# Node scores inside the projection, and both samples projected before the attention, in a graph network kernel

**Profile.** The page is one execution under the profiler, slowest core; times in us unless marked ns, Lnnn a source line. Parts: engine busy times, 40 slices in busy tenths (PEclk is TensorE's granted clock), DMA queues, the critical chain, the costliest instruction groups (busy, mean ns, idle before and its releaser), DMA issues.

```text
span 149.9 us, 2721 instructions; the slowest of 8 cores (147.3 to 149.9 us)
## 1 busy us (share of the span) xinstructions
PE 120.1 (80%) x922; PEld 86.2 (58%) x922; DVE 103.9 (69%) x298; ACT 79.1 (53%) x137; POOL 55.4 (37%) x102
## 2 busy tenths in 40 slices
PE   7702999999999998688866489999989999984500
PEld 7301888789778898265846355556555757533300
DVE  0004325975998877959795827899899789888682
ACT  3003113255443998325664499878699787822200
POOL 7991000003000633058353043040133462778673
PEclk9995556999999999999999999999999999999855
DMA  4379960000000000000545000077000000010011
GB/s 88 97 238 297 340 198 20 4 2 0 0 0 4 0 0 2 0 0 16 161 108 143 3 4 0 2 207 215 7 0 0 0 4 0 0 57 18 0 37 35
DMA packets 6511, 8.65 MB, mean 58 GB/s; under 512 B 864, under 2 KB 5344, under 8 KB 6240
## 3 DMA queue, kind: packets, MB, share of 16 engines
q1 hardware_dynamic: 5744, 7.54, 16.8%
q0 software_dynamic: 192, 0.52, 1.2%
q10 hardware_dynamic: 560, 0.40, 1.1%
HBM read 4.79 MB, written 0.52 MB: 35 GB/s over the span
## 4 chain that ended last, share of the span: by engine, by line
DVE 16%; PE 14%; POOL 9%; issue 8%; DMA 3%; ACT 3%; SPq 1%; POOLq 1%; DVEq 0%
PE sc L1612 5%; DVE probs L1185 5%; PE side L1625 4%; POOL rstd L512 4%; DMA Ks<-att 3%; DVE stat L1130 3%; ACT probs L720 2%; POOL var L507 2%; PE sc L1610 2%; DVE y1n L1141 2%; DVE mv L1134 1%; PE side L1579 1%; DVE attn L1163 1%; PE side L1432 1%; DVE low L1017 1%
## 5 line engine op out<-in xcount | busy, mean ns | idle before, releaser
L1612 PE MATMUL sc<-Qs,Ks 99*128 99x256 bf16 x128 | 23.3, 274 | 0.7 <-ACT probs L720 0.4
L1185 DVE TENSOR_TENSOR probs<-sc,neg_heads 128x1024 f32<-128x1024 f32 x18 | 21.4, 1219 | 2.8 <-PE sc L1612 2.7
L720 ACT ACTIVATE probs<-probs 128x1024 f32<-128x1024 f32 x18 | 18.8, 1056 | 3.7 <-DVE probs L1185 3.6
L1625 PE MATMUL side<-probs,v 128*32 128x256 f32 x256 | 17.1, 385 | 0.2 <-ACT probs L720 0.2
L1610 PE MATMUL sc<-neg_heads,ident_bf 128*128 128x256 bf16 x56 | 13.1, 274 | 3.8 <-DMA Ks<-att 3.4
L1612 PEld LDWEIGHTS sc<-Qs,Ks 99*128 99x128 bf16 x128 | 11.6, 98 | 6.8 <-DVE probs L1185 2.2
L720 ACT ACTIVATE probs<-sc 128x1024 f32<-128x1024 f32 x14 | 13.7, 1016 | 3.0 <-PE sc L1612 3.0
L512 POOL TENSOR_TENSOR rstd<-var,minus_half 128x1 f32<-128x1 f32 (+2 forms) x20 | 13.4, 671 | 1.6
L457 POOL TENSOR_TENSOR pos<-pos,neg 128x512 f32<-128x512 f32 x3 | 4.0, 1317 | 25.4 <-ACT neg L652 25.4
L1512 PE MATMUL side<-h,att 128*128 128x257 f32 x56 | 12.9, 381 | 0.0
L507 POOL TENSOR_SCALAR var<-mv 128x1 f32<-128x1 f32 (+2 forms) x20 | 4.9, 247 | 21.1 <-DVE mv L1134 20.7
(11 more groups left out here) (195 smaller groups left out, 261.5 us busy)
## 6 DMA issues: line engine op xcount, KB each, us to landing
Ks<-att SPq DMA_DIRECT2D x10, 128.0 KB, 2.4
Qs<-att SPq DMA_DIRECT2D x10, 128.0 KB, 3.4
probs<-in_adj_cols_dram SPq DMA_DIRECT2D x1, 1024.0 KB, 13.9
probs<-in_adj_rows_dram SPq DMA_DIRECT2D x1, 1024.0 KB, 16.6
xT<-in_x_cols_dram SPq DMA_DIRECT2D x2, 256.0 KB, 7.7
x_nat<-in_x_dram SPq DMA_DIRECT2D x2, 256.0 KB, 12.1
probs<-in_attention_rows_dram SPq DMA_DIRECT2D x1, 384.0 KB, 9.1
rows_b<-in_rows_dram SPq DMA_DIRECT2D x1, 320.0 KB, 13.4
```

Of the source, the lines that this page charges most:

```text
L720: nc.scalar.activation(probs[:, u % 2, e, :], src, ACT.Exp, scale=SCALE).then_inc(S["probs_ready"][s], 1)
L1185: nc.vector.tensor_tensor(probs[:, u % 2, e, :].rearrange("p (j i) -> p j i", i=HN), keys_of(sc[k % 2][:, :, :]), neg_heads[:, :, h * HN:( ...
L1612: last = nc.tensor.matmul(dst[:, j, :], Ks[s][:, g * GH + e, j * P:(j + 1) * P], Qs[s][:, g * GH + e, queries], start=not on_tensor(s, k), ...
L1625: last = nc.tensor.matmul(side(f"acc_{u}", s)[e * STRIP:(e + 1) * STRIP, 0:HN], v[s][:, j, g, e, :], probs[:, u % 2, e, j * HN:(j + 1) * H ...
```

**Timings so far.**

| what | value |
|---|---|
| three timed executions | 150.77, 150.39, 150.08 us, median 150.39 |
| span of the profiled execution (slowest core) | 149.9 us; the eight cores 147.3 to 149.9 |
| PE busy | 120.1 us (80%) |
| DVE (VectorE) busy | 103.9 us (69%) |
| ACT (ScalarE) busy | 79.1 us (53%) |
| POOL (GpSimd) busy | 55.4 us (37%) |
| DMA | 8.65 MB in 6511 packets |

**Task.**

```python
def _gat(inp, adj_mask, W, a):          # inp: (16, 512, 256) for the first one
    h = jnp.matmul(inp, W)
    F_ = h.shape[-1]
    f1 = jnp.matmul(h, a[:F_, 0])
    f2 = jnp.matmul(h, a[F_:, 0])
    e = jax.nn.leaky_relu(f1[:, :, None] + f2[:, None, :], 0.2)
    if adj_mask is not None:
        e = jnp.where(adj_mask[None, :, :] > 0, e, NEG_INF)
    att = jax.nn.softmax(e, axis=2)
    return jax.nn.elu(jnp.einsum('bij,bjf->bif', att, h))

def L0(x):                              # x: (16, 512, 128)
    out = relu(x @ mlp1_w + mlp1_b)     # 128 -> 256
    out = elu(_gat(relu(out), None, W_fc, a_fc)) + out
    out = relu(out @ mlp2_w + mlp2_b)   # 256 -> 128
    return relu(elu(_gat(relu(out), adj, W_hand, a_hand)) + out)

def L1(x):                              # 8 heads of 16 columns
    t = masked_softmax_attention(x @ w_qkv, adj)
    x = layernorm(x + t) * ln1_g + ln1_b
    return layernorm(x + relu(x @ w1 + b1) @ w2 + b2) * ln2_g + ln2_b

x = layernorm(x + L0(x))
x = layernorm(x + L1(x))
```

**Modification.** The bias columns are appended to `mlp1_w` by the host and arrive in the same load as `W1`. The attention vectors and the row parameters arrive as one row on one partition; products with a row of ones spread them over the partitions in PSUM, and ScalarE copies all but `a_fc` to SBUF. The score columns of `Wfc` go through the projection, whose products are now 258 columns wide; h and the scores share a tile, and the largest score is taken from it when all four tiles are copied. Both samples' hidden products and projections stand before the first attention product. Two relus go from ScalarE to VectorE, and the lists of all engines are reordered. PSUM banks are assigned anew for the head (not shown).

```diff
+        W1 = sb("W1", [P, H + HC + 4])
+        cols = W1[:, H:]
+        ones_row = sb("ones_row", [1, P])
...
-        h1 = each("h1", [P, T, H + 1])
+        h1 = each("h1", [P, T, 2 + H + 1])
...
+        wa_tmp = probs[:, 0, 1, 2 * P:2 * P + H]
+        row_in = probs[0:1, 0, 2:4, :].rearrange("p a c -> p (a c)")[:, 2 * C:2 * C + ROW_PARAMS]
...
+            def load_rows():
+
+                sp.dma_start(row_in[:, :], row_params.rearrange("(o n) -> o n", o=1)).then_inc(rows_loaded, 16)
...
             load_xT(0)
-            load_attention_rows()
+            load_rows()
             load_xT(1)
             load_adjacency()
             load_hand()
...
-                act.dma_start(W1[:, :], mlp1_w).then_inc(W1_loaded, 16)
+                act.dma_start(W1[:, :], mlp1_wc).then_inc(W1_loaded, 16)
                 act.dma_start(Wfc[:, :, 2:2 + H], W_fc.rearrange("(k p) n -> p k n", p=P)).then_inc(Wfc_loaded, 16)
-                act.dma_start(cols[:, :], columns).then_inc(cols_loaded, 16)
...
-                nc.scalar.copy(h1[s][:, t, 0:H], side(f"h1_{t}", s)[:, 0:H]
+                nc.scalar.copy(h1[s][:, t, 0:2 + H], side(f"h1_{t}", s)[:, 0:2 + H]
                                ).then_inc(S["h1_copied"][s], 1)
...
             def factors1(s):
 
-                act.wait_ge(S["f1_copied"][s], count("f1_copied", s))
+                act.wait_ge(S["h1_copied"][s], count("h1_copied", s, T))
                 act.wait_ge(S["arg1_ready"][s], count("arg1_ready", s, 3))
-                for i, column, scale in ((1, 1, 1.0), (2, 1, ALPHA), (0, 0, 1.0 - ALPHA)):
-                    nc.scalar.activation(fac1[s][:, :, i], f1[s][:, :, column], ACT.Exp, scale=scale,
+                for i, column, scale in ((0, 0, 1.0 - ALPHA), (1, 1, 1.0), (2, 1, ALPHA)):
+                    nc.scalar.activation(fac1[s][:, :, i], h1[s][:, :, column], ACT.Exp, scale=scale,
                                          bias=shift1[s][:, i:i + 1]).then_inc(S["fac1_ready"][s], 1)
...
+            def keep_rows():
+
+                act.wait_ge(rows_spread, 3)
+                nc.scalar.copy(rows_b[:, 0:4 * C], side("rows", 0)).then_inc(rows_kept, 1)
+                nc.scalar.copy(rows_b[:, 4 * C:5 * C], side("a_hand", 0)[:, 2 * C:3 * C]).then_inc(rows_kept, 1)
+                nc.scalar.copy(a_hand_b, side("a_hand", 0)[:, 0:2 * C]).then_inc(rows_kept, 1)
+
...
             load_tables()
             relu_out1(0, 0)
             relu_out1(0, 1)
-            relu_out1(1, 0)
             copy_h1(0, 0)
-            factors1(0)
             copy_h1(0, 1)
             copy_h1(0, 2)
             copy_h1(0, 3)
-            relu_out1(1, 1)
+            factors1(0)
+            copy_h1(1, 0)
+            copy_h1(1, 1)
+            copy_h1(1, 2)
+            copy_h1(1, 3)
+            keep_rows()
+            factors1(1)
             positive1(0, 0)
             positive1(0, 1)
             elu_twice1(0, 0, 0)
             elu_twice1(0, 0, 1)
             positive1(0, 2)
+            positive1(0, 3)
             elu_twice1(0, 1, 0)
-            positive1(0, 3)
             elu_twice1(0, 1, 1)
-            factors1(1)
-            copy_h1(1, 0)
             keep_occupied()
+            positive1(1, 0)
+            positive1(1, 1)
             relu_out2(0)
-            copy_h1(1, 1)
+            elu_twice1(1, 0, 0)
             copy_h2(0, 0)
             copy_h2(0, 1)
-            copy_h1(1, 2)
-            copy_h1(1, 3)
+            elu_twice1(1, 0, 1)
+            positive1(1, 2)
             low_branch2(0, 0)
             low_branch2(0, 1)
             low_branch2(0, 2)
             low_branch2(0, 3)
-            positive1(1, 0)
             exp_att2(0, 0)
-            positive1(1, 1)
-            elu_twice1(1, 0, 0)
             exp_att2(0, 1)
-            elu_twice1(1, 0, 1)
             exp_att2(0, 2)
             exp_att2(0, 3)
-            positive1(1, 2)
             positive1(1, 3)
             elu_twice1(1, 1, 0)
             elu_twice1(1, 1, 1)
...
 
             def set_constants():
                 nc.vector.memset(warm_bf[:, :].bitcast(F32), 0.0).then_inc(warm_set, 1)
+                nc.vector.memset(ones_row[:, :], 1.0).then_inc(row_set, 1)
                 nc.vector.memset(minus_one[:, :], -1.0).then_inc(dve_const_set, 1)
                 nc.vector.memset(zero_b[:, :], 0.0).then_inc(dve_const_set, 1)
...
             def attention_columns(W, a, width):
 
                 for end in range(2):
-                    link(nc.vector.tensor_tensor_reduce(out=wa_tmp[:, 0:width], in0=W[:, 2:2 + width],
-                                                        in1=a[:, end * width:(end + 1) * width], scale=1.0,
+                    link(nc.vector.tensor_tensor_reduce(out=wa_tmp[:, 0:width],
+                                                        in0=a[:, end * width:(end + 1) * width],
+                                                        in1=W[:, 2:2 + width], scale=1.0,
                                                         scalar=0.0, op0=ALU.mult, op1=ALU.add,
                                                         accum_out=W[:, end:end + 1]))
 
             def prepare_fc():
-                dve.wait_ge(a_loaded, 16)
+                dve.wait_ge(a_spread, 1)
                 dve.wait_ge(Wfc_loaded, 16)
                 for k in range(HC):
                     attention_columns(Wfc[:, k, :], a_fc_b, H)
 
             def prepare_hand():
                 dve.wait_ge(hand_loaded, W_HAND)
+                dve.wait_ge(rows_kept, ROWS_KEPT)
                 attention_columns(Wh[:, :], a_hand_b, C)
                 link(nc.vector.tensor_tensor(be1_b, be1_b, m2_b, ALU.add))
 
...
+            def relu_out1(s, f):
+                dve.wait_ge(S["out1_made"][s], count("out1_made", s, HC, f + 1))
+                nc.vector.tensor_scalar(out1[s][:, f, :], side(f"out1_{f}", s), b1c[:, f:f + 1], 0.0, ALU.add,
+                                        ALU.max).then_inc(S["out1_ready"][s], 1)
+
             def local_max1(s):
-                made = side("f1", s)[:, 0:2 * T].rearrange("p (t c) -> p t c", c=2)
-                dve.wait_ge(S["f1_made"][s], count("f1_made", s))
-                nc.vector.reduce_max(local1[s][:, :], made[:, :, 1], AX_X).then_inc(S["local1_ready"][s], 1)
-                nc.vector.tensor_copy(f1[s][:, :, :], made).then_inc(S["f1_copied"][s], 1)
+                dve.wait_ge(S["h1_copied"][s], count("h1_copied", s, T))
+                nc.vector.reduce_max(local1[s][:, :], h1[s][:, :, 1], AX_X).then_inc(S["local1_ready"][s], 1)
 
             def arguments1(s):
...
             set_constants()
             prepare_fc()
-            column_masks()
+            relu_out1(1, 0)
+            relu_out1(1, 1)
             local_max1(0)
             arguments1(0)
             clamp1(0)
-            row_masks()
             weights1(0, 0)
             weights1(0, 1)
+            local_max1(1)
             weights1(0, 2)
             weights1(0, 3)
-            row_flags()
-            prepare_hand()
-            prepare_heads()
+            arguments1(1)
+            column_masks()
+            clamp1(1)
+            weights1(1, 0)
             normalise1(0, 0)
             normalise1(0, 1)
-            unmask_empty_rows()
+            weights1(1, 1)
+            row_masks()
+            weights1(1, 2)
+            weights1(1, 3)
             normalise1(0, 2)
             normalise1(0, 3)
-            local_max1(1)
-            arguments1(1)
+            row_flags()
+            prepare_heads()
             finish_gat1(0, 1)
-            clamp1(1)
             bound_scores(0)
             residual0(0, 0)
             residual0(0, 1)
-            weights1(1, 0)
-            weights1(1, 1)
-            weights1(1, 2)
-            head_masks()
+            prepare_hand()
+            unmask_empty_rows()
+            normalise1(1, 0)
+            normalise1(1, 1)
             neighbour_max(0, 0)
             neighbour_max(0, 1)
             row_terms2(0)
-            weights1(1, 3)
+            normalise1(1, 2)
+            head_masks()
             arguments2(0, 0)
-            normalise1(1, 0)
             arguments2(0, 1)
-            normalise1(1, 1)
             arguments2(0, 2)
             arguments2(0, 3)
             mask_arguments2(0, 2)
             mask_arguments2(0, 3)
-            normalise1(1, 2)
+            bound_scores(1)
             normalise1(1, 3)
             normalise2(0, 0)
             finish_gat2(0, 0, 0)
...
             finish_gat2(0, 1, 1)
             statistics(0, 0, 0)
             finish_gat2(0, 1, 2)
-            bound_scores(1)
             statistics(0, 0, 1)
             scale_half(0, 0, 0)
             scale_half(0, 0, 1)
...
                 pe.wait_ge(warm_set, 1)
                 keep_busy(WARM_UP, banks[0])
...
+            def spread_row(dst, lo, hi):
+
+                return nc.tensor.matmul(dst, ones_row[:, :], row_in[:, lo:hi], start=True, stop=True)
+
+            def spread_attention():
```

(188 more changed lines are left out.)

3 lines of the change are left out of this document (removed), and 32 rows, old and new, of the table BANK.

**Predicted.** The prediction took the kernel there as bound first by loads, then by TensorE. Weights 3.2 to 4.8 us earlier, plus 1 to 2 us from scores, less some given back, made about 5.5 us less: 144.9 us, between 141.5 and 149.5.

**Outcome.** Slower: a run takes 2.2% more time than it did.

The kernel after the change takes 154.24 us (median; 153.81 to 154.50) where the kernel before took 150.53 beside it: ratio 1.0221, 95% interval 1.0176 to 1.0267. It is slower; the interval leaves open whether by more than 2%. Executions in which cores of one die ran at a lower clock than the rest are left out of every comparison here; they were frequent for the kernel in the second experiment, of which three of ten executions count. The profiled execution spans 152.3 us on its slowest core (146.5 to 152.3 over the eight).

The account below looks back on a forecast made before the run.

Parts of the forecast that it names:

- The loads: Early queue: with 0.4 MB fewer broadcast bytes ahead, the projection's weights land 1 to 2.5 us earlier.
- The wait behind them: Before the projection: it waits first for its weights and their reductions, and so starts between 10.4 and 12 us.
- The head's end: Start of sample 0's first attention weights: at 20.6 to 22.2 us, 3.2 to 4.8 us earlier.
- Everything behind it should move with it: Behind sample 0's head scores, whose start (84.64 us before) sets the end: all later work moves with that start.
- some back: VectorE: sample 1's masks and weights ahead of sample 0's normalisation lose part of the gain; no size given.
- The 1 to 2 us from sample 1's missing score products: Behind the first weights: sample 1's 1.84 us of scores no longer sit between sample 0's products, about 1 to 2 us more.
- The way to the other side: Weights land near 11 us, eight projection tiles at low clock (8 us more), sample 0 waits: about 152 us; slower, chance 0.08.

Follow-up runs that it names:

- the second experiment: The kernel after the change with sample 1's attention steps put back behind sample 0's on VectorE, ScalarE and TensorE: 146.34, 146.84 and 147.05 us.

**Why the prediction was wrong.**

The prediction was 144.9 us, 5.5 less than before; the kernel became 3.7 us slower. The main cause is the new order of the lists, not the new head (the loads, the hidden products and the projections). Sample 1's first attention was put ahead of sample 0's steps on TensorE, VectorE and ScalarE, which lengthened the way from sample 0's first attention weights (`weights1`) to the end of its second attention from 32.7 to 40.4 us on the slowest core. With sample 1's attention, and the mask steps among it, put back to where they stood before, and the whole new head kept, the kernel took 146.3 to 147.1 us beside 151.4 of the kernel before, and that way took 32.6 us. On all eight cores the rest of the span, from the first weights on, took 123.2 to 125.5 us before the change, 129.4 to 131.5 with it, and 122.3 to 124.7 with the attention put back.

- **The loads: right, and more than forecast. The wait behind them: wrong.** The reductions of the projection's weights (`prepare_fc`) were forecast to start 1 to 2.5 us earlier and to be what the projection waits for, so that it starts between 10.4 and 12 us. They start 4.18 us earlier (6.89 against 11.07) and are done by 8.7 us on the slowest core. There the projection starts at 13.16 us, straight behind the hidden products, and at 9.20 to 12.18 on the others. The first relu starts at 8.77 instead of 13.33 us.
- **The head's end: right on the slowest core, by luck.** Weights were forecast at 20.6 to 22.2 us; they start at 21.01 on the slowest core and at 17.05 to 20.03 on the others. On the slowest core the gain of the loads was eaten by hidden products at half speed (6.73 us for eight, 3.7 to 4.1 on five other cores), which the forecast did not have. With the one-row product that spreads the attention vector moved behind sample 0's hidden products the first weights start at 18.45 us or sooner on every core, and the ratio to the kernel before falls from 1.022 to 1.010.
- **"Everything behind it should move with it": this step failed.** The prediction named the cost, sample 1's masks and weights ahead of sample 0's normalisation on VectorE, and put it down, without a size, as giving "some back" of 5.5 us. It measures 3.19 us up to sample 0's residual (`residual0`; 16.50 against 13.31 us), 2.10 us more up to its neighbour maxima (`neighbour_max`; 7.02 against 4.92), and 2.38 us up to the end of its second attention (16.89 against 14.51), 7.7 us in all against a head start of 4.4. The first part is VectorE waiting for sample 1's factors (1.23 us at 27.85) and making its weights ahead of sample 0's normalisation, and TensorE making sample 1's products ahead of sample 0's transposes. In the second, TensorE makes sample 1's products before sample 0's next hidden products, which start 2.12 us behind the residual's start instead of 0.83 (39.63 and 39.57 us), and ScalarE makes sample 1's positive parts before sample 0's relu, which starts at 42.44 us instead of 41.56. The third is nearly all half clock: it was 14.84 us where the clock was kept. With the old order the step held: the first head scores start at 79.21 us instead of 84.64 (85.88 with the change), and the span is 5.4 us shorter than before, the time 4.5. With VectorE's and ScalarE's lists alone moved part of the way back, the kernel takes 150.8 us, a ratio of 0.997: half of the way in time, and 2.3 of 7.8 us of the way through these three parts. How the rest divides between TensorE's list and the weights still made early on VectorE stays open.
- **What the moved work had been doing: not seen.** TensorE had no idle time between 45 and 52 us before, because sample 1's projection and attention filled the wait for sample 0's neighbour maxima and arguments. Moved ahead, they delayed sample 0 and left TensorE busy for 2.58 us of these 7; the granted clock then averaged 0.60 over the next 8 us, and 26 products of the second attention took 5.24 us (3.17 where dummy products in the gap kept the full clock). Part 1 of "TensorE: Matmul & The Clock Gate" in the Trainium skill says that throttling is the default and that activity releases it; the trace agrees in that the clock fell behind the emptied stretch, but dummy products in it kept the full clock on two of eight cores only. The clock is not the main cause: 5.3 of the 7.7 us were lost before the second attention was prepared, at a granted clock of 1.00. On the two cores that kept it, the clock fell later instead, in sample 1's second attention (5.96 and 5.92 us against 4.3), and their spans (148.7 and 146.8 us) were like those of cores without the dummy products (149.0 and 146.9).
- **The 1 to 2 us from sample 1's missing score products: did not show.** With the old order put back and those products, 1.84 us of TensorE, gone, the way to sample 0's residual was only 0.29 us shorter than before (13.02 against 13.31), so most of their time had filled a wait.
- **The way to the other side that the prediction named.** It had the weights landing near 11 us, the projection tiles at half clock for 8 us more, and a sample 0 that waits behind sample 1, for about 152 us, with a chance of 0.08. Only the last came true: the weights had landed by 6.9 us on the slowest core, and the tiles take 1.03 to 1.10 us. That its time lies near the measured 154.2 us is luck, as it was built on the 8 us.

**What to carry to other kernels.**

When a change moves one sample's work ahead of another's, take from the profile before what that work did where it stood: a busy TensorE in a stretch where the other sample only waits is filler, and taking it away costs twice, ahead in the queue and behind in an empty stretch. Price every interposed step in each engine's list between the earlier start and the next join; a head start counts only as far as the slowest list lets it through. Put the new head in with the old order first, and reorder as a change of its own.

**What was unexpected of the hardware.**

- **Behind a one-row product three cores were late to reach full speed.** On the slowest core the one-row product (2.04 us) and the eight hidden products behind it (6.73 us) ran at half speed, and two more cores needed 2.04 and 2.07 us for the one and 5.4 for the eight. On the other five the one-row product took 1.09 to 1.45 us and the eight 3.7 to 4.1. With the one-row product moved behind sample 0's hidden products, it took 1.12 us on every core and the eight 4.6 or less. The records show a granted clock of 1.00 on the slowest core in that stretch (4.6 to 13.2 us), so the durations look like the half clock and the records don't. The Trainium skill, "TensorE: Matmul & The Clock Gate", section "Seeing it yourself", warns that such clock events can be unreliable; this stretch agrees. Why some cores stayed slow longer than others was not settled.
- **Sums on GpSimd stretch those on VectorE.** With sample 1's sum on GpSimd moved into it (53.20 us, 1.71 us), VectorE's masking of two tiles took 2.68 us instead of 1.28, on the path to the second attention; with sample 1's attention put back the sum started only near the masking's end (49.38 us, with the masking from 48.38 to 49.66), which took 1.28 again. The Trainium skill, "SBUF — State Buffer", section "Who interferes with whom", says that a VectorE instruction with two SBUF inputs contends with a GpSimd instruction that reads SBUF; the trace agrees.
